# Reordering one stage of a pipelined decay-attention and softmax loop: projection, low-rank product, values, second decay and output sum

## What was changed

On TensorE the context projection of g goes in front of the low-rank product of i, the mixing of h in front of the first decay, and the values are computed in two halves with the second decay between them. On ScalarE the second decay's activations go in front of the copy of the values. On VectorE the output sum of g goes from behind the decayed queries to in front of the first norm. The amount of work is the same.

```diff
@@ tensor
-            def values(i):
-                project_tokens(bank[3], wv_s, y0t).then_inc(s["v_ready"], 1)
+            def values(i, t):
+                for c in range(CH):
+                    last = mm(bank[3][:, t * D:(t + 1) * D], y0t[:, c, t * P:(t + 1) * P], wv_s[:, c, :], c == 0, c == CH - 1)
+                if t == NT - 1:
+                    last.then_inc(s["v_ready"], 1)
...
                 if begin:
                     conditioned(i, 1)
-                    conditioned_lora(i)
                 if finish:
                     context_projection(g)
                 if begin:
+                    conditioned_lora(i)
+                mixed(h)
+                if begin:
                     decay_first(i)
-                mixed(h)
-                if begin:
-                    values(i)
+                    values(i, 0)
                     decay_second(i)
+                    values(i, 1)
                 if finish:
                     second_norm(g)
@@ scalar
                     keep_y0(i)
                     keep_decay_first(i)
+                    keep_decay_second(i)
                     keep_decay_values(i)
-                    keep_decay_second(i)
@@ vector
                 keep_z(h)
+                if finish:
+                    output_rows(g)
                 first_norm(h)
                 if begin:
                     decays(i)
                     inverse_decays(i)
                 if begin:
                     keep_decayed(i)
                     keep_decayed_queries(i)
-                if finish:
-                    output_rows(g)
```

More of the change, by code:

```diff
@@ L823, in groups @@
                 if begin:
-                    decay_first(i)
+                    conditioned_lora(i)
                 mixed(h)
                 if begin:
-                    values(i)
+                    decay_first(i)
+                    values(i, 0)
                     decay_second(i)
+                    values(i, 1)
                 if finish:
@@ L864, in _ @@
             decay_first(0)
-            values(0)
+            values(0, 0)
             decay_second(0)
+            values(0, 1)
             keys(0)
@@ L1137, in _ @@
             keep_decay_first(0)
+            keep_decay_second(0)
             keep_decay_values(0)
-            keep_decay_second(0)
             keep_x(0)
```

## The program it belongs to

```python
# x [64, 64, 256], cond_8 [64, 8]
def reference(...):
    # 1. conditioned low-rank product, then linear attention with decay
    y0 = x @ W_base.T + b_base + 2 * sum_e w[b, e] * (x @ As[e].T) @ Bs[e].T
    q, k, v = (y0 @ w_.T).reshape(B, T, 16, 16)  for w_ in (q_w, k_w, v_w)
    lc  = sigmoid(tanh(y0 @ cs_w1.T + cs_b1) @ cs_w2.T + cs_b2)      # first, second decay
    lam = clip(sigmoid(decay_params) * (1 + 0.2 * lc), 0, 0.9995)
    # per step: state = state * lam + k v^T;  y = q state
    x = x + y @ o_w.T
    # 2. per-sequence mixed weights, softmax attention, top-2 mixture of experts
    z = einsum('bnt,bot->bno', x, einsum('bg,got->bot', cond_8, weight * mask)) + bias
    z2 = z + softmax_attention(layernorm(z)) @ Wo
    m  = layernorm(z2)
    return x + z2 + sum over the top 2 of 8 experts of gate * (gelu(m @ W1[e] + b1[e]) @ W2[e] + b2[e])
```

## Baseline

| | before |
|---|---|
| median of 3 runs | 1167.76 us (1166.12 to 1170.42) |
| profiled execution, its own time | 1168.15 us |
| span of the profile | 1166.4 us |
| TensorE matmul busy | 1030.6 us (88%) |
| VectorE busy | 700.2 us (60%) |
| ScalarE busy | 447.9 us (38%) |
| GpSimd busy | 350.0 us (30%) |
| mean granted TensorE clock | 0.937 |

### One profiled run, no edit

The page is one execution under the profiler, slowest core; times in us unless marked ns, Lnnn a source line. Parts: engine busy times, 40 slices in busy tenths (PEclk is TensorE's granted clock), DMA queues, the critical chain, the costliest instruction groups (busy, mean ns, idle before and its releaser), DMA issues.

```text
span 1166.4 us, 31274 instructions
## 1 busy us (share of the span) xinstructions
PE 1030.6 (88%) x10600; PEld 860.5 (74%) x10617; DVE 700.2 (60%) x1780; ACT 447.9 (38%) x940; POOL 350.0 (30%) x377
## 2 busy tenths in 40 slices
PE   3898799999999999999999976089999999999985
PEld 2787677777777777777777754078888888888874
DVE  1301477777777778777787755445555555555543
ACT  1364444444444444444445423032233223332231
POOL 3200113234223423242323323312333333333322
PEclk9899899989999899899998977589999999999998
DMA  8497033314331333134322347636433333333321
GB/s 294 145 314 263 11 127 128 119 44 144 136 121 42 136 136 127 53 118 144 117 80 92 136 182 290 217 88 156 61 55 51 52 46 52 55 49 42 39 39 20
DMA packets 104522, 131.72 MB, mean 113 GB/s; under 512 B 56640, under 2 KB 93696, under 8 KB 96928
## 3 DMA queue, kind: packets, MB, share of 16 engines
q1 hardware_dynamic: 85552, 107.63, 28.6%
q0 software_dynamic: 13488, 18.27, 9.3%
q10 hardware_dynamic: 5440, 5.28, 1.4%
HBM read 63.39 MB, written 58.44 MB: 104 GB/s over the span
## 4 chain that ended last, share of the span: by engine, by line
PE 41%; issue 31%; POOL 13%; DMA 5%; DVE 3%; another core or an unknown queue 3%; ACT 1%; SPq 1%; POOLq 0%; ACTq 0%; DVEq 0%
PE bank L577 41%; POOL rows_by_expert L524 5%; DMA rows_by_expert<-rows,pos_u 4%; POOL shift L502 4%; POOL rows L515 1%; POOL rows L513 1%; POOL rstd L507 1%; DVE w_all L1274 1%; DMA rows_by_expert<-pad_row 1%; DVE w_all L1294 0%; DVE w_all L1268 0%; SPq L407 0%; SPq L303 0%; DVE hid_s L1569 0%
## 5 line engine op out<-in xcount | busy, mean ns | idle before, releaser
L577 PE MATMUL bank<-w_all 32*128 32x64 f32 (+5 forms) x6016 | 466.1, 289 | 63.4 <-DVE w_all L1289 22.3
L577 PEld LDWEIGHTS bank<-w_all 32*128 32x128 f32 (+4 forms) x6016 | 367.8, 166 | 143.9 <-issue 71.5
L577 PE MATMUL bank<-sxt,w_all 128*128 128x256 f16 (+1 forms) x1872 | 202.4, 265 | 31.3 <-DMA sxt<-rows_by_expert 30.8
L1169 ACT ACTIVATE stage<-bank,b_all 128x256 f32<-128x256 f32 (+1 forms) x312 | 124.9, 452 | 258.0 <-PE bank L577 257.3
L577 PEld LDWEIGHTS bank<-sxt,w_all 128*128 x1872 | 173.6, 98 | 55.8 <-issue 33.3
L577 PE MATMUL bank<-w_all,hid_s 128*128 x1704 | 192.5, 273 | 6.4 <-DVE hid_s L1569 5.0
L577 PEld LDWEIGHTS bank<-w_all,hid_s 128*128 128x128 f16 x1704 | 165.2, 98 | 28.8 <-issue 9.5
L563 POOL DMA_INDIRECT out<-ys,tails x71 | 115.4, 1626 | 31.9 <-issue 28.7
L1567 DVE CAST hid_s<-stage 128x512 f16<-128x512 f32 (+1 forms) x156 | 63.7, 409 | 81.6 <-ACT stage L1169 77.4
L502 POOL TENSOR_TENSOR shift<-row_max,diag_ones 128x512 bf16<-128x512 f32 x64 | 65.4, 1044 | 150.3 <-DVE row_max L1342 112.0
L1569 DVE TENSOR_TENSOR hid_s<-stage,hid_s 128x512 f16<-128x512 f32 (+1 forms) x156 | 100.7, 646 | 5.4
(11 more groups left out here) (175 smaller groups left out, 987.3 us busy)
## 6 DMA issues: line engine op xcount, KB each, us to landing
stage<-fw SPq DMA_DIRECT2D x16, 1024.0 KB, 6.8
z_weights<-w_all SPq DMA_DIRECT2D x8, 2048.0 KB, 8.5
w_all<-z_weights SPq DMA_DIRECT2D x16, 1024.0 KB, 6.5
w_split<-hid_s SPq DMA_DIRECT2D x16, 1024.0 KB, 4.9
w_all<-w_split SPq DMA_DIRECT2D x8, 2048.0 KB, 7.9
w_all<-x_t SPq DMA_DIRECT2D x16, 256.0 KB, 2.9
out<-acc ACTq DMA_DIRECT2D x16, 256.0 KB, 2.1
sxt<-rows_by_expert SPq DMA_TRANSPOSE x156
```

Source lines behind the costliest of these rows:

```text
L577: return nc.tensor.matmul(o, l, r, start=first, stop=last, skip_group_check=True)
L1169: last = A(hid[:, f, 0:n_rows], bank[n][:, (f % 2) * TB:(f % 2) * TB + n_rows], ACT.Gelu_apprx_tanh, scale=1.0 / W_SCALE, bias=b1_all[:, b ...
```

## Timing with the edit

New time over old: 0.9664, so faster.

The kernel after the change takes 1129.55 us (median of 4 runs, 1128.76 to 1130.17) against 1167.7 us before (median of 4 runs here, 1166.12 to 1170.42): a ratio of 0.9664, 95% interval 0.964 to 0.9688. It is 38 us faster; the forecast was 1152 us, with 1146 as its lower bound.

What follows compares the result with a forecast made beforehand. TensorE, almost unbroken, was taken as the bound, its one sizeable wait being for VectorE's decayed queries. Saving 1.2 to 1.3 us in 14 iterations, 17 to 18 us, less 2 us for the clock, gave 1152 us, range 1146 to 1163.

Steps and rivals of the forecast that it cites:

- The chain: Second decay ahead of half the values: decays 1.3 us earlier, TensorE's wait 1.6 to about 0.3, 17 to 18 us gained.
- The clock: On TensorE, 2 us taken off the gain for iterations with a falling granted clock and a denser engine drawing more falls.
- VectorE as a second bound: Context projection about 0.87 us earlier moves norm work up by 0.9, so VectorE is free for the earlier decays.
- The output sum: On VectorE, one more 0.7 us pass before the first norm fits into the 0.88 us waited for GpSimd's power.
- The other side: On TensorE, mixing waits for the residual sum and second decay for its tanh: about 1178 us, slower with chance 0.04.

## Afterwards

### Why the prediction had the direction right and the size wrong

**The main cause.** The kernel became 38 us faster because TensorE's pause in front of the decayed scores shrank from 1.58 to 0.24 us in each iteration, and this paid twice. About 16 us of 13 iterations are the shorter chain (shortest iteration 36.57 to 35.34 us); about 18 us are TensorE's clock, which before stood at 1.2 instead of 2.4 GHz for several microseconds behind the pause in most iterations, and which afterwards seldom fell. With the pause of the old kernel filled by three useless matmuls, nothing else changed, the time fell from 1168.94 us (the kernel before, measured beside it) to 1148.57 us. With the pause put back into the new kernel by two useless VectorE passes the time was 1162.58 instead of 1129.55 us.

**The chain: right.** The prediction said that splitting the values and letting ScalarE do the second decay first would make the decays 1.3 us earlier, that VectorE would be free by then, and that the pause would be about 0.3 us. Measured: clamp 1.25 us earlier, pause 0.24 us. Its 17 to 18 us for 14 iterations stand against 16.0 measured over 13.

**The clock: the step that failed, in sign and size.** The prediction took 2 us off its gain, for iterations with a low clock and "for a denser PE drawing more such falls". It should have added some 18. The trace of before had the evidence: iterations of 36.6 and of 39.3 us from the same instructions, with a granted clock of 1.00 up to the pause (297 to 318 us) and 0.81 in the half behind it (318 to 336 us). In these windows the numbers are length, busy time and records of TensorE, its weight loads, VectorE, ScalarE and GpSimd, then the granted clock, DMA share and GB/s:

```profile
297.20:318.06 20.86, 19.27 (x104) 15.22 (x105) 16.81 (x33) 10.27 (x22) 8.39 (x9) 1.00 0.49 177
318.06:336.50 18.44, 17.71 (x319) 14.62 (x320) 12.30 (x47) 7.36 (x13) 4.09 (x4) 0.81 0.09 28
```

Looked at in finer windows, the clock was 1.00 at 312 to 316 us, TensorE had nothing to do at 317, and the clock was 0.50 from 319 to 325, about one microsecond after the score matmuls had begun. The falls came behind the idle time. They were read as the price of density, and it is the pause that they followed. The clock of the long regular part of the loop went from a mean of 0.94 to 0.99 as TensorE got denser.

The Trainium skill, "TensorE: Matmul & The Clock Gate", section "Part 1: The HAM clock gate", says that a hardware monitor of TensorE's recent busy-ness gates its clock, and that the half rate belongs to idleness while activity releases it. The traces agree in direction: at half rate 54.6 us of the 13 iterations with the long pause, 10.2 us with the short one. The section "A second HAM failure mode: psum-queue depth-cycling" tells of short idle times between matmul groups that make the clock swing between the two levels. Its case is another kernel; the swing behind pauses of 1.58 us here resembles it.

**VectorE as a second bound: right, and needed.** The prediction let the earlier context projection move the norm work up so that VectorE would not hold the decays back. With the decay part alone (the values split around the second decay, and ScalarE's second decay in front of its value copy) the kernel took 1138.58 us and its pause stayed at 0.69 us: the clamp then followed directly on the normalising. With the projection, mixing and output sum moved but the decay part left out it took 1169.29 us, no gain. So the second part is worth 0 us alone and 8 to 9 us on top of the first. None of that is clock: what lies above the shortest iteration was 4.6 us in 13 with the decay part alone and 4.8 with both.

**The output sum: nearly free, not quite.** The prediction fitted it into the 0.88 us that VectorE waited for GpSimd. It fits, but GpSimd's power operation beside it took 1.10 instead of 0.69 us, so the normalising came only 0.4 us earlier and not 0.9. It ended just as ScalarE finished the decays; no run moved the sum back alone, so what this costs stays open; it can hardly be more than the 0.24 us of pause that each iteration still has.

**The other side: did not happen.** In this rival mixing waits for the residual sum and the second decay for its tanh. Its wording puts these waits at 2 us more than the 1.3 us won, its sum (14 x 0.7) at 2 us in all, and only the latter gives its 1178 us. The mixing and the low-rank product in front of it took 3.08 us together, against about 2.99 without any wait (the 3.87 us of mixing and eight value records before, less four records at 0.22): an estimate of 0.1 us of waiting. In the same iteration the tanh ended at 293.47 us and the second decay started at 293.95, without waiting for it.

**What stays open.** Why one pause of 1.58 us is followed by a fall and the next is not was not settled; and the length of the pause alone does not rank the kernels: 0.69 us brought no more falls than 0.24 (3 of 13), and 0.29 us, behind the filling matmuls, only 1. In the kernel after, the three falls left (near 165, 309 and 558 us) begin at the same place of the loop, behind the narrow score matmuls and the short waits around them (0.24 and 0.55 us, and 1.01 for the first); what part these waits and the narrow matmuls have in it was not tried. The ten falls of the kernel before, too, begin 0.9 to 2.8 us after the score matmuls have started. Shares of 16 and 18 us come from one trace of each kernel.

### What to carry to other kernels

When a kernel's iterations of equal work have two lengths, lay the granted clock beside TensorE's timeline in fine windows before costing any change: a pause followed by a half-rate stretch costs its own length and the slow stretch too, here about as much again. The quickest proof is to fill the pause with useless matmuls; if the kernel gets faster, the wait is worth more than the chain says, here about twice as much. And when a chain on one engine is shortened, check which engine holds the next bound: two moves that look separate may be worth nothing, or much, only together.

### What the runs showed of the hardware

- Adding TensorE work made the kernel faster: three fp32 matmuls of 256 columns more in every group, in the pause, and 1148.57 instead of 1168.9 us.
- GpSimd's power on 128x2 elements has a median of 0.695 us before and 1.10 us in every kernel in which VectorE's output sum (two fp32 inputs of 128x512, both in SBUF) runs beside it. The Trainium skill, "GPSIMD Engine Reference", section "Specifications", says that GpSimd shares its SBUF interfaces with VectorE, and that VectorE instructions with two SBUF inputs contend for them. The traces agree, with 0.4 us on that one operation:

```profile
L494 POOL TENSOR_TENSOR rstd<-var_e,expo x16: 692/695/731, 110.8 to 693.3; 128x2 f32<-128x2 f32 x16
```

  after the change (min, median and max in ns, as above):

```profile
L494 POOL TENSOR_TENSOR rstd<-var_e,expo x16: 727/1103/1106, 108.9 to 654.4; 128x2 f32<-128x2 f32 x16
```
